# Memory attention on one core: the output product is copied by ScalarE, scaled and added by GpSimd, and VectorE's reciprocal moves into the next batch

## The chip, the cores and the metric

The kernel runs on one core of a Trainium2 chip. The metric is the device time of one execution in microseconds; of several executions the median counts.

## The reference

Two layers of attention and feed-forward are applied to `x`, 32 batches of 100 rows by 256. Only the first step, memory attention, is touched. For one batch it computes, with `ctx` the batch's memory of 1444 rows by 256 (keys and values alike):

```python
Q = layernorm(x) @ W_q.T
scores = coef * (Q @ ctx.T)
scores = scores - max(scores)
thr = top_k(scores, 54)[..., -1:]
att = softmax(where(scores < thr, -inf, scores))
x = x + (att @ ctx) @ W_o.T
```

The softmax's division by the row's sum is done last in the kernel: the product with `W_o` is scaled by one over the sum, row by row, and added to `x`.

## The kernel before, in words

The program is a sequence of blocks with a barrier behind each. `memory_attention` is the block in question. It handles the 32 batches one after the other; in it TensorE (PE), VectorE (DVE), ScalarE (ACT), GpSimd (POOL) and the queue of SyncE each run a program of their own, in a written order, and meet at semaphores. In the loops a turn handles one batch, and several batches are under way in it. With b the batch that VectorE searches, a turn is:

- PE (`turn`, L477 to L515 and L467): 24 transposes that turn the context of batch b+1 (`ctr`, L477); transposes of the weights of batch b-1 (`at`, L499); the scores of b+1 (L488); the mix of b-1, 48 matmuls over the context (`ov`, L510); the product with `W_o` (`y`, a part of the bank of `ov`, L515), which sets `y_full`; last a tiny matmul that counts the rows for which the short search does not do (`short_rows`, L467), for batch b. That one waits for VectorE's `short`.
- ACT (`turn`): copies of the turned context (L555), of the weights (L577, L579), `exp` of batch b (L570), a copy of the scores of b+1 out of PSUM (L561), a copy of the mix `oT` (L584), and a pass over the mask (L566).
- DVE (`choose`): 48 short `max` over pieces of the scores (L642), a reduction (L646), seven rounds of `max` and `match_replace` over the 384 candidates (L623 to L630), `short` (L649); then, as `between`, the residual of batch b-1 (L670): `X = y * rinv + X`, which reads `y` from PSUM and waits for `y_full`; then a copy of PE's count (L653) into SBUF, a load of it into a register and a branch (L654 to L659; one batch of 32 takes the long search over all scores); then the weights `att` with their row sum `esum` (L663), and the reciprocal `rinv` of that sum (L666), which waits for L663 to have ended.
- POOL: a copy of the queries of a batch into `qb` (L453).

`stand_alone` (L92) increments a semaphore by itself, as an instruction of the sequencer between two waits. The loops of DVE, ACT and POOL hold two batches, that of PE four; the first and last batches stand outside them. The order on each engine is that in which the code issues.

```python
            def choose(b, u, between=None):
                ...
                if between:
                    between()
                dve.wait_ge(short_full, b + 1)
                ch.link(dve.tensor_copy(count[:], short_sum))
```

Of the kernel before, what the change touches and what calls it, by code (L numbers as in the profile page):

```python
# [21 lines left out]
ALU = mybir.AluOpType  # L22
# [344 lines left out]
def memory_attention(g, t, w, ct_dram):  # L367
# [21 lines left out]
    nmax = g.sb("nmax", [S, 1])  # L389
    esum = g.sb("esum", [S, 1])  # L390
    rinv = [g.sb(f"rinv{u}", [S, 1]) for u in range(2)]
    mt = [g.sb(f"mask{u}", [S, L]) for u in range(2)]
    tr = [g.ps(f"ctr{r}", [P, KC, D]) for r in range(2)]
# [12 lines left out]
    at_full, at_free, pv_full, oT_ready = g.sem("at_full"), g.sem("at_free"), g.sem("pv_full"), g.sem("oT_ready")  # L406
    y_full, y_done = g.sem("y_full"), g.sem("y_done")
    ct_out = g.sem("ct_out")
# [4 lines left out]
    with nc.Block() as block:  # L413
# [36 lines left out]
        @block.gpsimd  # L450
        def _(pool):
            def copy_queries(i, u):
                pool.tensor_copy(qb[u][:], t["QT"][:, :, bass.ds((i * 2 + u) * S, S)]).then_inc(qb_full, 1)  # L453
            for u in range(2):
                copy_queries(0, u)
            with pool.Fori(1, PAIRS) as i:
                for u in range(2):

                    pool.wait_ge(s_full, i * 2 + u - 1)
                    copy_queries(i, u)  # L460

        @block.tensor
# [84 lines left out]
        def _(act):  # L547
# [34 lines left out]
            def copy_mix(b):  # L582
                act.wait_ge(pv_full, b + 1)
                act.activation(oT[:], ov[:, 0:KC * P].rearrange("p (k s) -> p k s", k=KC)[:, :, 0:S], ACT.Copy).then_inc(oT_ready, 1)  # L584

            for r in range(2):
                act.sem_inc(tr_free[r], 1)
            act.sem_inc(at_free, 2)
            act.sem_inc(att_ready, 2)
            def turn(b, i, u):  # L590
                copy_context(b + 1)

                copy_weights(b - 1, 1 - u)
                exps(b, u)
                copy_scores(b + 1, 1 - u)
                copy_mix(b - 1)
                look(b, i, u)

            copy_context(0, True)
# [4 lines left out]
            look(0, 0, 0)  # L604
            with act.Fori(0, PAIRS - 1) as i:
                for n in range(2):
                    turn(i * 2 + 1 + n, i + n, 1 - n)
            copy_weights(B - 2, 0)
            exps(B - 1, 1)
            copy_mix(B - 2)  # L610
            look(B - 1, PAIRS - 1, 1)
            copy_weights(B - 1, 1)
            copy_mix(B - 1)

        @block.vector
        def _(dve):
            ch = Chain(dve, chain, g.passed)
            SEARCH = 2 * ROUNDS - 1
            LINKS = 1 + SEARCH + 1 + SEARCH + 1

# [13 lines left out]

            def choose(b, u, between=None):


                ch.loop(b, 0, LINKS)
                dve.wait_ge(sb_full, b + 1)
                stand_alone(dve, g.passed)  # L640
                for n in range(CUTS):
                    dve.max(cand[:, n, :], sc[u][:, cuts[n]:cuts[n + 1]]).then_inc(cand_done, 1)  # L642

                dve.wait_ge(cand_done, b * CUTS + CUTS)
                stand_alone(dve, g.passed)
                ch.link(dve.tensor_reduce(eighth[:], cand[:, :, 7], AX.X, ALU.max))  # L646
                row = cand[:].rearrange("s n e -> s (n e)")
                search(row, row, negate_max)
                dve.tensor_tensor(short[:], eighth[:], top[:, CLIP_K - 1:CLIP_K], ALU.is_gt).then_inc(short_ready, 1)  # L649
                if between:  # L650
                    between()
                dve.wait_ge(short_full, b + 1)
                ch.link(dve.tensor_copy(count[:], short_sum))  # L653
                rows = dve.value_load(count[:].bitcast(U32), min_val=0, max_val=2 ** 31 - 1)  # L654
                n = ch.n
                with dve.If(rows > 0):
                    search(sc[u][:], work[:])
                with dve.Else():
                    dve.sem_inc(chain, SEARCH)  # L659
                ch.n = n + SEARCH  # L660
                dve.wait_ge(exp_done, b + 1)

                dve.scalar_tensor_tensor(out=att[:], in0=sc[u][:], scalar=top[:, CLIP_K - 1:CLIP_K], in1=att[:],  # L663
                                         op0=ALU.is_ge, op1=ALU.mult, accum_out=esum[:]).then_inc(att_ready, 1)
                dve.wait_ge(att_ready, b + 3)
                ch.link(dve.reciprocal(rinv[u][:], esum[:]))  # L666

            def residual(b, u):
                dve.wait_ge(y_full, b + 1)
                dve.scalar_tensor_tensor(out=t["X"][:, b, :], in0=y, scalar=rinv[u][:, 0:1], in1=t["X"][:, b, :],  # L670
                                         op0=ALU.mult, op1=ALU.add).then_inc(y_done, 1)

            dve.sem_inc(y_done, 1)
            choose(0, 0)
            choose(1, 1, lambda: residual(0, 0))
            with dve.Fori(1, PAIRS) as i:
                for u in range(2):
                    b = i * 2 + u
                    choose(b, u, lambda: residual(b - 1, 1 - u))
            residual(B - 1, 1)  # L680


# [1242 lines left out]
```

## Time and profile before

| what | us |
|---|---|
| median of 3 runs | 3417.67 (3413.49 to 3421.64) |
| the profiled execution's own time | 3419.28 |
| its span in the trace | 3417.5 |
| memory attention in it: first `max` of a batch to the last residual | 105.1 to 767.7 |
| start of the first and of the last `att` (L663) | 128.8 and 748.6 |

Of the profiled execution's 3419.28 us, 3417.5 are the span that the trace shows; what lies around it is 1.8 us. A row of the trace names the engine, the line of the kernel and the tiles it writes and reads; times are microseconds from the span's start. In brackets stands how long the engine was idle before, and what ended that. "PEld" is PE's loading of weights, "issue" is time in which the engine waited for nothing that the profile shows, and a name with a q is the engine's sequencer.

### The profile page before, as it was taken

To read this page: it belongs to the slowest core of one execution; us is meant where nothing else is said; L and a number is where in the kernel's file an instruction comes from. 1 tells how busy PE (TensorE), PEld (TensorE's weight loads), DVE (VectorE), ACT (ScalarE), POOL (GpSimd) and SP (SyncE) were. 2 spreads that over 40 slices of the span, in tenths; PEclk is the share of its full clock that TensorE was granted. 3 is DMA by queue.
4 is the path that set the end of the run, shared out by engine and by line. 5 is a ranking of instruction groups with operands and counts; after the bars stand their busy time and mean duration, and the time that the engine had idled before them with its cause. 6 is when DMAs were issued, how large, how long until landed. Compare 5 with 4: busy or idle time off the path is not lost. (4 is left out here: it accounts for less than half of the span.)

```text
span 3417.5 us, 79626 instructions
## 1 busy us (share of the span) xinstructions
PE 2946.6 (86%) x29357; PEld 1989.4 (58%) x29357; DVE 2056.1 (60%) x5803; ACT 1668.5 (49%) x2587; POOL 585.6 (17%) x650
## 2 busy tenths in 40 slices
PE   4798879885999995899999999999999999999537
PEld 3466556662666663566666666666666666666414
DVE  3577787863354545656565656666666666666366
ACT  2444434432243433455555555555555555555447
POOL 0000000000000002323232313232323222231000
PEclk7899989976999997999999999999999999999869
DMA  2544534511001014444444444444444444443201
GB/s 61 206 186 178 194 124 185 187 66 52 16 28 30 28 30 114 121 122 107 118 103 111 112 108 110 112 111 109 120 107 122 107 122 107 122 107 88 65 21 37
DMA packets 116607, 354.73 MB, mean 104 GB/s; under 512 B 11916, under 2 KB 43544, under 8 KB 108184
## 3 DMA queue, kind: packets, MB, share of 16 engines
q1 hardware_dynamic: 116376, 351.20, 36.6%
q8 instruction: 200, 3.28, 0.4%
q14 instruction: 31, 0.25, 0.0%
HBM read 142.22 MB, written 66.98 MB: 61 GB/s over the span
## 5 line engine op out<-in xcount | busy, mean ns | idle before, releaser
L1579 DVE TENSOR_REDUCE block_max<-front 100x1 f32<-100x512 f32 (+1 forms) x1536 | 944.5, 653 | 685.2 <-PE front L1349 683.6
L1507 ACT ACTIVATE probs<-hs 128x800 f32<-128x800 f32 (+1 forms) x768 | 635.2, 832 | 210.2 <-PE hs L1385 207.7
L1349 PE MATMUL front<-k_stack,hq_stack 96*100 96x512 bf16 (+1 forms) x1536 | 511.9, 381 | 67.1 <-DVE block_max L1579 51.2
L1556 POOL TENSOR_TENSOR k_rest<-k_rest,k_parts 128x512 f32<-128x512 f32 (+1 forms) x192 | 215.3, 1122 | 1224.1 <-ACT k_parts L1488 1222.9
L1385 PEld LDWEIGHTS hs<-hq_stack,k_stack 99*128 99x128 bf16 x6144 | 362.6, 99 | 90.8 <-issue 5.5
L1385 PE MATMUL hs<-hq_stack,k_stack 99*128 99x100 bf16 x6144 | 405.9, 208 | 1.5 <-issue 1.0
L1337 PE MATMUL front<-wvT,hctxT 128*128 128x256 f32 x1536 | 384.2, 394 | 5.6 <-ACT k_rest L1486 2.9
L1332 PE MATMUL front<-hctxT,wkT 128*128 128x512 f32 (+1 forms) x768 | 357.0, 589 | 17.6 <-DMA hctxT<-context_turned 15.9
L1401 PE MATMUL hacc<-probs,values 128*17 128x100 f32 x12288 | 345.2, 253 | 1.7 <-ACT probs L1507 0.9
L1337 PEld LDWEIGHTS front<-wvT,hctxT 128*128 128x128 f32 x1536 | 279.2, 191 | 106.0 <-DVE block_max L1579 53.1
L1349 PEld LDWEIGHTS front<-k_stack,hq_stack 96*100 96x100 bf16 x1536 | 172.2, 125 | 251.1 <-issue 123.1
L1401 PEld LDWEIGHTS hacc<-probs,values 128*17 128x17 f32 x12288 | 251.5, 98 | 92.2 <-issue 85.8
L1492 ACT ACTIVATE values<-front 128x512 f32<-128x512 f32 x192 | 114.6, 597 | 310.7 <-PE front L1337 310.7
L1486 ACT ACTIVATE k_rest<-front,bk 128x512 f32<-128x512 f32 (+1 forms) x192 | 127.0, 661 | 209.1 <-PE front L1332 201.9
L871 PE MATMUL ey<-W,hT 128*100 128x256 f32 x1024 | 226.4, 380 | 0.0
L1561 POOL TENSOR_TENSOR k_parts<-k_rest,k_parts 128x512 bf16<-128x512 f32 (+1 forms) x192 | 212.2, 1105 | 15.4
L510 PEld LDWEIGHTS ov<-attT,ctx 128*128 128x128 f32 (+1 forms) x1536 | 193.1, 200 | 22.3 <-issue 11.5
L510 PE MATMUL ov<-attT,ctx 128*128 128x100 f32 (+1 forms) x1536 | 202.8, 289 | 1.3 <-ACT attT L579 1.3
L861 PE MATMUL up<-XNT,W 128*128 (+1 forms) x512 | 184.5, 507 | 16.9 <-ACT hT L933 10.6
L871 PEld LDWEIGHTS ey<-W,hT 128*100 128x100 f32 x1024 | 169.5, 167 | 49.7 <-issue 1.4
L1332 PEld LDWEIGHTS front<-hctxT,wkT 128*128 128x128 f32 x768 | 133.0, 193 | 106.0 <-issue 102.4
L642 DVE MAX8 candidates<-scores 100x8 f32<-100x30 f32 (+1 forms) x1536 | 143.1, 180 | 62.7 <-ACT scores L561 46.9
(267 smaller groups left out, 3264.6 us busy)
## 6 DMA issues: line engine op xcount, KB each, us to landing
k_stack<-k_parts SPq DMA_DIRECT2D x384, 361.0 KB, 6.9
context_turned<-ctxT SPq DMA_DIRECT2D x32, 1444.0 KB, 5.8
hctxT<-context_turned SPq DMA_DIRECT2D x32, 1444.0 KB, 11.2
ctx<-in_ctx_dram SPq DMA_DIRECT2D x32, 1408.0 KB
mask<-in_mask_BxSxS_ff_dram SPq DMA_DIRECT2D x32, 564.1 KB
q_stacks<-q_stackT SPq DMA_DIRECT2D x32, 300.0 KB, 2.6
hq_stack<-q_stacks SPq DMA_DIRECT2D x64, 150.0 KB, 2.2
W<-in_L_ffn_w_dram SPq DMA_DIRECT2D x4, 1024.0 KB
```

The costliest lines, as they stand in the source:

```text
L510: last = pe.matmul(ov[:, k * P:k * P + S], C[u][0:WIDTH[j], j, k * P:(k + 1) * P], attT[0:WIDTH[j], j, :], start=(j == 0), stop=(j == CHUN ...
L861: last = pe.matmul(up[n % UR][:, 0:GT], t["W1"][:, k, c, f * P:(f + 1) * P], t["XNT"][:, c, bass.ds(gi * GT, GT)], start=(c == 0), stop=(c ...
L871: last = pe.matmul(yp[m % YR][0:S, 0:D], hT[:, k, f, j * S:(j + 1) * S], t["W2"][:, k, f, :], start=(f == 0), stop=(f == FC - 1))
L1332: last = pe.matmul(r[:, 0:m], t["wkT"][:, kk, k * P:(k + 1) * P], CT[1 - u if ahead else u][:, kk, c:c + m], start=(kk == 0), stop=(kk == ...
L1337: last = pe.matmul(r[:, (j % 2) * D:(j % 2 + 1) * D], CT[1 - u if ahead else u][:, kk, j * P:(j + 1) * P], t["wvT"][:, kk, :], start=(kk = ...
L1349: last = pe.matmul(r[0:S, 0:m], QS[u][0:STACK, h, :], KS[u][0:STACK, h, c:c + m], start=True, stop=not masked)
L1385: last = pe.matmul(dst, KSF[u][:, c:c + P], QS[u][:, f * HH + h, :], start=True, stop=not masked)
L1401: last = pe.matmul(acc[z:z + VW, (a // 4) * S:(a // 4 + 1) * S], V[u][:, j, a, :], pr[v % PRS][:, h // HQ, (h % HQ) * S:(h % HQ + 1) * S], ...
L1507: act.activation(pr[v % PRS][0:WIDTH[j], :, :], sc[v % 2][0:WIDTH[j], :, 0:HQ * S], ACT.Exp).then_inc(e_done, 1)
L1556: pool.tensor_tensor(rest, rest, kparts[:, 0, k, c:c + z], ALU.subtract).then_inc(mid_done, 1)
L1561: pool.tensor_tensor(kparts[:, 2, k, c:c + z], rest, kparts[:, 1, k, c:c + z], ALU.subtract).then_inc(split_done, 1)
L1579: dve.tensor_reduce(bmax[:, h, n:n + 1], r[0:S, 0:BLOCKS[n][1]], AX.X, ALU.max).then_inc(free[i % RING], 1)
```

## The change

ScalarE copies `y` to a buffer in SBUF (`yb`, two of them) at the end of its turn, `copy_y`; that copy, and no longer VectorE's residual, frees the bank of `ov` for PE (`y_done`). GpSimd takes the scaling by `rinv` and the addition to `X`, as two instructions (`residual`), behind the copy of the queries of four batches later in its program. VectorE loses the residual; its reciprocal of batch b-1 stands behind the 48 `max` of batch b (`invert`), with `esum` in two buffers. Two more batches of DVE and two of ACT stand outside the loops, and one pair of POOL's.

```diff
-    esum = g.sb("esum", [S, 1])
+    esum = [g.sb(f"esum{u}", [S, 1]) for u in range(2)]
     rinv = [g.sb(f"rinv{u}", [S, 1]) for u in range(2)]
+    yb = [g.sb(f"y_rows{u}", [S, D]) for u in range(2)]
...
+            def residual(b, u):
+                pool.wait_ge(y_done, b + 2)
+                stand_alone(pool, g.passed)
+                pool.wait_ge(rinv_done, b + 1)
+                stand_alone(pool, g.passed)
+                pool.tensor_scalar(yb[u][:], yb[u][:], rinv[u][:, 0:1], None, ALU.mult).then_inc(added, 1)
+                pool.wait_ge(added, b * 2 + 1)
+                pool.tensor_tensor(t["X"][:, b, :], yb[u][:], t["X"][:, b, :], ALU.add).then_inc(added, 1)
+
             for u in range(2):
                 copy_queries(0, u)
-            with pool.Fori(1, PAIRS) as i:
+            for u in range(2):
+                pool.wait_ge(s_full, u + 1)
+                copy_queries(1, u)
+            with pool.Fori(2, PAIRS) as i:
                 for u in range(2):
 
                     pool.wait_ge(s_full, i * 2 + u - 1)
                     copy_queries(i, u)
+                    residual(i * 2 + u - 4, u)
+            for b in range(B - 4, B):
+                residual(b, b % 2)
...
+            def copy_y(b, u, again=True):
+                act.wait_ge(y_full, b + 1)
+                if again:
+                    stand_alone(act, g.passed)
+                    act.wait_ge(added, b * 2 - 2)
+                act.activation(yb[u][:], y, ACT.Copy).then_inc(y_done, 1)
+
...
-            def turn(b, i, u):
+            def turn(b, i, u, again=True):
                 copy_context(b + 1)
 
                 copy_weights(b - 1, 1 - u)
...
                 copy_scores(b + 1, 1 - u)
                 copy_mix(b - 1)
                 look(b, i, u)
+                copy_y(b - 1, 1 - u, again)
...
-            LINKS = 1 + SEARCH + 1 + SEARCH + 1
+            LINKS = 1 + SEARCH + 1 + SEARCH
...
-            def choose(b, u, between=None):
+            def invert(b, u, again=True):
+
+                if again is None:
+                    return
+                dve.wait_ge(att_ready, b + 3)
+                stand_alone(dve, g.passed)
+                if again:
+                    dve.wait_ge(added, b * 2 - 2)
+                dve.reciprocal(rinv[u][:], esum[u][:]).then_inc(rinv_done, 1)
+
+            def choose(b, u, again=True):
...
                     dve.max(cand[:, n, :], sc[u][:, cuts[n]:cuts[n + 1]]).then_inc(cand_done, 1)
 
+                invert(b - 1, 1 - u, again)
                 dve.wait_ge(cand_done, b * CUTS + CUTS)
...
-                if between:
-                    between()
                 dve.wait_ge(short_full, b + 1)
...
-                                         op0=ALU.is_ge, op1=ALU.mult, accum_out=esum[:]).then_inc(att_ready, 1)
-                dve.wait_ge(att_ready, b + 3)
-                ch.link(dve.reciprocal(rinv[u][:], esum[:]))
-
-            def residual(b, u):
-                dve.wait_ge(y_full, b + 1)
-                dve.scalar_tensor_tensor(out=t["X"][:, b, :], in0=y, scalar=rinv[u][:, 0:1], in1=t["X"][:, b, :],
-                                         op0=ALU.mult, op1=ALU.add).then_inc(y_done, 1)
+                                         op0=ALU.is_ge, op1=ALU.mult, accum_out=esum[u][:]).then_inc(att_ready, 1)
 
             dve.sem_inc(y_done, 1)
-            choose(0, 0)
-            choose(1, 1, lambda: residual(0, 0))
-            with dve.Fori(1, PAIRS) as i:
+            choose(0, 0, None)
+            choose(1, 1, False)
+            choose(2, 0, False)
+            choose(3, 1)
+            with dve.Fori(2, PAIRS) as i:
                 for u in range(2):
-                    b = i * 2 + u
-                    choose(b, u, lambda: residual(b - 1, 1 - u))
-            residual(B - 1, 1)
+                    choose(i * 2 + u, u)
+            invert(B - 1, 1)
```

Three places in the order of instructions follow; a row has the line, the operation, the tiles and in brackets the semaphores waited for ("topk_chain" is VectorE's own). "ISA" and "REGISTER_ALU" are the sequencer's.

VectorE, in its loop, from `att` of one batch to the reduction of the next; before, with its lines:

```order
L663 SCALAR_TENSOR_TENSOR att,esum<-scores,top,att 100x1444 [waits exp_done]
L665 REGISTER_ALU
L666 RECIPROCAL rinv<-esum 100x1 [waits att_ready]
L80 REGISTER_ALU
L639 REGISTER_ALU [waits topk_chain]
L642 MAX candidates<-scores 100x8 [waits scores_copied]
L642 MAX candidates<-scores 100x8 x47
L644 ISA
L646 TENSOR_REDUCE eighth<-candidates 100x1 [waits cand_done]
```

The same place in the changed kernel, with its lines (L700 is `att`, L680 the `max`, L671 the reciprocal):

```order
L700 SCALAR_TENSOR_TENSOR att,esum<-scores,top,att 100x1444 [waits exp_done]
L680 MAX candidates<-scores 100x8 [waits scores_copied]
L680 MAX candidates<-scores 100x8 x47
L667 REGISTER_ALU
L670 ISA [waits att_ready]
L671 RECIPROCAL rinv<-esum 100x1 [waits scaled_added]
L683 ISA
L685 TENSOR_REDUCE eighth<-candidates 100x1 [waits cand_done]
```

The reciprocal, with the waits for `att` and for itself, has left the place between `att` and the first `max`, and stands behind the 48 `max`, ahead of the wait for them.

VectorE, in its loop, from `short` to the copy of PE's count; before:

```order
L649 TENSOR_TENSOR short<-eighth,top 100x1 [waits topk_chain]
L670 ISA [waits y_full]
L670 SCALAR_TENSOR_TENSOR X<-ov,rinv,X 100x256
L653 COPY short_rows<-at 1x1 [waits short_full]
```

The changed kernel there:

```order
L688 TENSOR_TENSOR short<-eighth,top 100x1 [waits topk_chain]
L690 COPY short_rows<-at 1x1 [waits short_full]
L80 REGISTER_ALU
L691 TENSOR_LOAD short_rows [waits topk_chain]
```

The residual and its wait for `y_full` are gone from between the two.

GpSimd, one batch of its loop in the changed kernel; before, the loop held the wait for the scores and the copy of the queries alone:

```order
L454 ISA [waits scores_full]
L454 COPY qb<-QT 128x200
L456 REGISTER_ALU
L458 REGISTER_ALU [waits y_done]
L460 ISA [waits rinv_done]
L460 TENSOR_SCALAR y_rows<-y_rows,rinv 100x256
L461 ISA
L462 ISA [waits scaled_added]
L462 TENSOR_TENSOR X<-y_rows,X 100x256
```

The scaling and the addition have come behind the copy, each with its wait.

## Rows read from the trace of the kernel before

**Rows 1.** Who waited for whom, 105 to 770 us: total us, times, longest.

```profile
PE at L467 <- DVE short L649: 25.0, 22, 1.8
DVE X L670 <- PE ov L515: 24.0, 9, 16.8
...
DVE candidates L642 <- DVE rinv L666: 15.8, 31, 0.8
```

**Rows 2.** Timeline of DVE, one turn: start, us, engine, line, operation, count.

```profile
380.00 1.72 DVE L663 SCALAR_TENSOR_TENSOR att<-scores,top,att 100x1444 f32<-100x1444 f32 x1 [1.08 <-DVEq L659]
...
382.64 4.47 DVE L642 MAX8 candidates<-scores 100x8 f32<-100x30 f32 x48 [0.71 <-DVE rinv L666]
...
397.37 0.16 DVE L649 TENSOR_TENSOR short<-eighth,top 100x1 f32<-100x1 f32 x1
397.54 0.48 DVE L670 SCALAR_TENSOR_TENSOR X<-ov,rinv,X 100x256 f32 x1
397.94 0.14 DVE L653 COPY short_rows<-at 1x1 f32<-1x1 f32 x1
399.15 1.72 DVE L663 SCALAR_TENSOR_TENSOR att<-scores,top,att 100x1444 f32<-100x1444 f32 x1 [1.08 <-DVEq L659]
...
401.42 1.74 DVE L642 MAX8 candidates<-scores 100x8 f32<-100x30 f32 x18 [0.34 <-DVE rinv L666]
```

**Rows 3.** Timeline of PE: a loop's end, then one turn from count to count.

```profile
358.83 0.19 PE L467 MATMUL at<-ones,short 100*1 100x1 f32 x2 [1.30 <-DVE short L649]
359.43 2.91 PE L477 MATMUL ctr<-ident,ctx 128*128 128x128 f32 x12 [0.41 <-issue]
...
378.15 0.19 PE L467 MATMUL at<-ones,short 100*1 100x1 f32 x2
...
394.89 1.11 PE L515 MATMUL ov<-o0T,oT 128*100 128x256 f32 x4 [0.42 <-ACT oT L584]
397.59 0.19 PE L467 MATMUL at<-ones,short 100*1 100x1 f32 x2 [1.58 <-DVE short L649]
```

**Rows 4.** Windows: stretch, length, busy us of PE, PEld, DVE, ACT, POOL, PEclk, DMA share, GB/s.

```profile
359.40:364.40 5.00, 4.94 (x25) 3.89 (x26) 3.64 (x23) 3.00 (x6) 0.00 (x0) 0.68 0.71 269
```

**Rows 5.** Groups by line, 105 to 770 us: busy us, mean ns, idle before.

```profile
L666 DVE RECIPROCAL rinv<-esum 100x1 f32<-100x1 f32 x32 | 5.2, 164 | 1.1
```

**Rows 6.** Timeline of batch 0, the one without a residual ahead of the copy.

```profile
126.70 0.19 PE L467 MATMUL at<-ones,short 100*1 100x1 f32 x2
...
126.93 0.14 DVE L653 COPY short_rows<-at 1x1 f32<-1x1 f32 x1 [7.00 <-PE at L467]
...
128.82 1.72 DVE L663 SCALAR_TENSOR_TENSOR att<-scores,top,att 100x1444 f32<-100x1444 f32 x1 [1.75 <-DVEq L659]
```

**Rows 7.** Timeline of ACT and PE at the end of a turn.

```profile
376.73 0.34 ACT L584 ACTIVATE oT<-ov 128x200 f32<-128x200 f32 x1 [4.47 <-PE ov L510]
...
376.96 1.40 ACT L566 ACTIVATE mask<-mask 100x1444 f32<-100x1444 f32 x1
377.12 1.11 PE L515 MATMUL ov<-o0T,oT 128*100 128x256 f32 x4 [0.42 <-ACT oT L584]
...
378.25 0.19 ACT L566 ACTIVATION_READ_ACCUMULATOR mask<-mask  x1
```

**Rows 8.** Groups of POOL by line and form, the whole span.

```profile
L1556 POOL TENSOR_TENSOR k_rest<-k_rest,k_parts 128x512 f32<-128x512 f32 x128 | 152.3, 1190 | 1157.5 <-ACT k_parts L1488 1156.9 <-POOL k_parts L1561 0.5
...
L1559 POOL CAST k_parts<-k_rest 128x512 bf16<-128x512 f32 x128 | 78.0, 609 | 21.4 <-POOL k_rest L1556 21.4
L1556 POOL TENSOR_TENSOR k_rest<-k_rest,k_parts 128x420 f32<-128x420 f32 x64 | 63.0, 984 | 66.7 <-ACT k_parts L1488 66.0 <-POOL k_parts L1561 0.7
```

**Rows 9.** Instructions of L1630, in a later stage: ns min/median/max.

```profile
L1630 DVE TENSOR_TENSOR ho<-ho,bo_row x32: 425/1193/1195, 1489.5 to 3217.6; 100x256 f32<-100x256 f32 x32
```

**Rows 10.** Timelines of DVE, then of POOL, around one of them.

```profile
1723.11 1.19 DVE L1630 TENSOR_TENSOR ho<-ho,bo_row 100x256 f32<-100x256 f32 x1
...
1722.86 1.17 POOL L1556 TENSOR_TENSOR k_rest<-k_rest,k_parts 128x512 f32<-128x512 f32 x1 [1.37 <-ACT k_parts L1488]
```

More of the change, by code:

```diff
@@ L406, in memory_attention @@
     at_full, at_free, pv_full, oT_ready = g.sem("at_full"), g.sem("at_free"), g.sem("pv_full"), g.sem("oT_ready")
-    y_full, y_done = g.sem("y_full"), g.sem("y_done")
+    y_full, y_done, added, rinv_done = g.sem("y_full"), g.sem("y_done"), g.sem("scaled_added"), g.sem("rinv_done")
     ct_out = g.sem("ct_out")
@@ L604, in _ @@
             look(0, 0, 0)
-            with act.Fori(0, PAIRS - 1) as i:
+            for n in range(2):
+                turn(1 + n, n, 1 - n, False)
+            with act.Fori(1, PAIRS - 1) as i:
                 for n in range(2):
@@ L611, in _ @@
             look(B - 1, PAIRS - 1, 1)
+            copy_y(B - 2, 0)
             copy_weights(B - 1, 1)
             copy_mix(B - 1)
+            copy_y(B - 1, 1)
         @block.vector
```

## The prediction

> **What bounds the kernel now.** Only memory attention is touched, so I read that stage. First the waits: who stood still for whom [rows 1]. PE waited for VectorE's `short` in 22 turns, 25.0 us together; VectorE waited for PE's `y` 9 times, 24.0 us, of which 16.8 is the one wait at the stage's end and 7.2 lie in eight turns. So VectorE sets the pace in most turns, and PE is close behind. Second, the timeline of VectorE [rows 2]: from `att` to `att` it is never idle for long. The turn from 380.00 to 399.15 takes 19.15. Behind `att` stand the reciprocal and a gap of 0.71 ahead of the first `max`; in the next turn, without a loop's end, that gap is 0.34, so that turn's own length is 0.37 less, 18.78. The mean is 18.97. Third, PE's side [rows 3]: from the end of one count, 378.34, PE works without waiting for VectorE to the end of `y`, 396.00, and a count takes 0.12 more past the overlap: 17.78. It then waits 1.58, up to the count at 397.59. Each fourth turn its loop's branch adds 0.41, so PE's own mean is 17.88.
>
> Where VectorE waits for `y`, PE has been slow just before. At 359.43, after it had stood idle for 1.30 and 0.41 [rows 3], the granted clock is 0.68 over 5 us [rows 4]: a part of the context's transposes ran at 1.2 GHz, not 2.4.
>
> **The change, part by part.**
>
> *The reciprocal leaves the link from `att` to the first `max`.* The gaps ahead of the `max` are 15.8 us in 31 turns [rows 1], the reciprocal is 5.2 and its own gap 1.1 [rows 5]: 22.1, or 0.71 a turn. In the new order nothing stands between `att` and the `max` but waits that were met long ago, so the sequencer can have the `max` ready while `att` runs its 1.72. The row for that is the residual: its `y_full` had long come, and it starts at 397.54, when `short` (397.37 and 0.16) ends [rows 2]. I take the whole 0.71. The other end: only the reciprocal and its gap go, 6.3 / 31 = 0.20 (a rival below).
>
> *The reciprocal behind the 48 `max`.* It costs between 0 (it hides in the wait for the last `max`) and 0.30 (its 0.164 [rows 5] and as much again for two sequencer steps). The 48 `max` start every 0.093 us (4.47 / 48, [rows 2]), so a short instruction partly overlaps; I take 0.14.
>
> *The residual leaves VectorE.* It lasts 0.48 but lay beside the way of `short` through PE's count and back. The copy came at 397.94, 0.40 behind the residual's start, and in batch 0, which has no residual there, it came 126.93 - 126.70 = 0.23 after the start of PE's count [rows 6]. PE starts the count at 397.59 [rows 3], 0.06 behind the end of `short`, so the copy can come 0.29 behind `short`, not 0.41: 0.12 a turn. Bounds 0 and 0.17. In a turn where `y` comes last, PE's count is early and the residual's 0.40 itself goes, but for a tenth: some 0.3.
>
> VectorE's own turn is then 18.97 - 0.71 + 0.14 - 0.12 = 18.28. PE's 17.78, or 18.19 at its loop's end, stay under that: PE waits 0.50, or 0.09. With no wait of 1.3 left I expect fewer falls of the clock.
>
> *ScalarE's copy of `y`.* The pass over the mask stands ahead of it: 376.96 to the end of its accumulator at 378.44, 0.21 behind the end of `y`, 377.12 + 1.11 = 378.23 [rows 7]. A copy of 128x200 out of PSUM takes 0.34 there; for 256 columns I take 0.39, and it ends 0.64 behind `y`. PE needs the bank again for the mix, some 10 us later (`at` and the scores lie between), and ScalarE's next copy of a turned context waits for PE's transposes, 0.7 behind the end of the count. So it costs nothing; uncovered it would be 0.39 a turn.
>
> *GpSimd's two instructions.* No row has them. The cast of 512 columns takes 0.609, the two-input addition 1.190, and 0.984 for 420 [rows 8]: for 256 columns I estimate 0.40 for the scaling and 0.62 for the addition (0.984 less 164 columns at (1.190 - 0.984) / 92). Between dependent ones lies 0.17 (21.4 / 128). With 0.3 for two waits ahead, the scaling runs from 0.94 to 1.34 behind the end of `y` and the addition from 1.51 to 2.13. Queued behind them is only the copy of the next queries, which has a turn's time; who waits for `added` does so a turn or more later.
>
> But they meet `att`. In a later stage VectorE's L1630, a two-input addition in SBUF of 256 columns, takes 0.425 at the least and 1.193 at the median of 32 [rows 9]. In the one at 1723.11 GpSimd's addition had begun at 1722.86 and ended at 1724.03; L1630 ended at 1724.30 [rows 10]. It lost 0.77, so it got on 0.15 ahead of the other's end. `att` too has two SBUF inputs. After the change it falls due 0.06 + 0.23 + 0.14 + 1.08 = 1.51 behind `short` [rows 2, 6], and `y` ends 0.50 ahead of `short`: 2.0 behind `y`, while the addition ends at 2.13. Less the 0.15, nothing is lost in these turns. Each fourth turn, without PE's slack, `att` falls due at 1.6, just behind the addition's start at 1.51, and loses 2.13 - 0.15 - 1.6 = 0.38, at most 0.47 had it come with the start; I take 0.47, a mean of 0.12 a turn. Bounds: 0 and 0.62, the whole addition in every turn.
>
> The Trainium skill, "SBUF — State Buffer", section "Who interferes with whom", says that a VectorE instruction with two SBUF inputs contends with a GpSimd instruction that reads SBUF, and that the one that started first keeps the shared ports to its end, the other waiting in full. By that rule of the Trainium skill L1630 should have lost the 0.92 from 1723.11 to 1724.03; the row shows 0.77. By the Trainium skill's rule each fourth `att` would lose 0.62 and the others some 0.06, which makes 29 x 0.20 = 5.8 in place of the 3.5 that stands in my sum, and a time 2.3 longer.
>
> *Ends.* Two more batches of VectorE run outside the loop; batch 0 took 1.75 from copy to `att` there, loop turns 1.08 [rows 2, 6]: 1.0 for both. At the stage's end `y` goes through ScalarE and GpSimd, 0.64 - 0.21 + 0.3 + 0.40 + 0.17 + 0.62 = 1.9 instead of 0.48: 1.4. These two cost 2.4.
>
> **The sum.** In the first and the last turn PE has other work, and VectorE waits; I give these 0.3 each, 0.6. The other 29 (the long search among them) gain 18.97 - 18.28 = 0.69: 20.0. Of the 7.2 us of waits for `y`, I count half as gone: 3.6. Together 24.2. Less the meeting with GpSimd, 29 x 0.12 = 3.5, and the ends, 2.4: 18.3. From the profiled execution's 3419.28 that leaves 3401.0. That execution is 1.6 above the median of the runs; by the median, 3417.67, it is **3399**.
>
> **The rivals.**
>
> *No meeting.* If GpSimd's addition ends before `att`, or begins behind it, nothing is lost: 24.2 - 2.4 = 21.8, 3396. For it: most turns stand near that already. Against: the fourth turns, where `att` and the addition fall together. Chance 0.20.
>
> *Every `att` meets the whole addition.* If GpSimd's answer is some 0.4 us later than I estimate, the addition has just begun when `att` is due in every turn, and each loses up to 0.62: 29 x 0.62 = 18.0, a gain of 24.2 - 18.0 - 2.4 = 3.8, 3414. For it: the operations have no row, and 0.4 in 2.13 is not much. Against: a late `att` gives PE time to be ahead in the next turn. By the Trainium skill's rule above it is the price of one whole GpSimd instruction. Chance 0.15.
>
> *The gap stays.* If the sequencer issues the `max` only when `att` has ended, the link loses 0.20 and not 0.71: 29 x (0.20 + 0.12 - 0.14) = 5.2, with 0.6 and 1.8 of the waits 7.6, less 2.4 about 5, 3412. Then PE has its slack, and GpSimd is done before `att`. Against it stands the residual's start [rows 2]. Chance 0.08.
>
> *Slower: GpSimd's pair holds VectorE.* If `att` falls due just as the scaling begins, and the addition follows without letting `att` in between, each turn loses 0.40 + 0.17 + 0.62 = 1.19: 29 x 1.19 = 34.5 against 24.2 - 2.4, 12.7 slower, 3430. It decides from the point where the scaling begins some 1.0 later than the 0.94 I estimate. Against it: the 0.17 between the two. Chance 0.07. Something in later stages or none of these, near no change: 0.05.
>
> **How the numbers follow.** My forecast, 3399, has 0.45. About 0.2%, 6.8 us, is what a measurement of this kernel can tell from no change. Forecast and first rival lie beyond it, 0.65, and with some of the second and third, which shade into the forecast, faster has 0.74; within 0.2% 0.18 (what is left of these, and the rest), slower 0.08. The range reaches down to no meeting and a free reciprocal (21.8 + 29 x 0.14 = 25.9, and the ends for less: 3390) and up to the second rival: 3390 to 3415. Outside lie the slower rival and part of the rest.
>
> **What would show it.** Right: the `max` within 0.1 of the end of `att`; the reduction about 0.14 later behind the last `max`; the count's copy 0.29 behind `short`; `att` to `att` 18.3 to 18.6 in most turns, and PE's wait for `short` near 0.5. The meeting shows as an L700 longer than 1.72, in some turns, with GpSimd's addition under it. Wrong: `max` 0.3 or more behind `att` (third rival), L700 at 2.3 in every turn (second) or 2.9 (slower), PE waiting for `y_done`, or ScalarE's context copies later behind the count.

## The result and the profile after

The changed kernel takes 3383.47 us in the median of 4 runs (3380.33 to 3391.2), against 3416.32 (3413.49 to 3421.64, 4 runs) before. The ratio is 0.9905, 95% interval 0.9884 to 0.9927: faster by 32.9 us, where 18.3 was forecast, and below the range given. The profiled execution took 3381.71, its span 3379.9, that is 37.6 less than before. Of the five executions of e2 below, one, at 3627.75 us and a lower granted clock (0.81 against 0.95), is left out of its ratio; the other four lie between 3386.21 and 3390.72.

Where that lies, from `att` to `att` in the two traces:

| piece | before | after | gain |
|---|---|---|---|
| first `max` to first `att` | 23.7 | 23.4 | 0.3 |
| first turn | 20.73 | 20.49 | 0.2 |
| 28 ordinary turns, mean | 19.14 | 18.10 | 29.1 in all |
| the turn with the long search | 42.66 | 41.81 | 0.9 |
| last turn | 20.42 | 17.94 | 2.5 |
| last `att` to the next stage's first statistics (the tail) | 19.8 | 17.5 | 2.3 |
| memory attention | 663.2 | 628.0 | 35.2 |

The first `max` also came 2.1 earlier, at 103.0 instead of 105.1. That is not the change's: over the eleven profiled executions of this study it lies between 103.0 and 109.1 in no order of the kernels. So "the stage" below is the time from the first `max` to the next stage's first statistics.

The waits of the changed kernel, 103 to 731 us (total us, times, longest), against [rows 1]:

```profile
DVE short_rows L690 <- PE at L483: 20.8, 32, 6.8
...
PE at L483 <- DVE short L688: 3.6, 4, 2.0
```

PE hardly waits for `short` any more: 3.6 us in four waits instead of 25.0 in 22. VectorE's wait is now the count's way through PE, at least 0.28 in each of 32 turns. VectorE over one turn, against [rows 2] (start, us, engine, line, operation; in brackets the idle time before):

```profile
328.22 1.72 DVE L700 SCALAR_TENSOR_TENSOR att<-scores,top,att 100x1444 f32<-100x1444 f32 x1 [1.08 <-DVEq L696]
329.87 0.08 DVE L700 DVE_READ_ACCUMULATOR att<-scores,top,att 100x1 f32 x1
329.87 4.47 DVE L680 MAX8 candidates<-scores 100x8 f32<-100x30 f32 x48
334.25 0.14 DVE L671 RECIPROCAL rinv<-esum 100x1 f32<-100x1 f32 x1
334.48 0.24 DVE L685 TENSOR_REDUCE eighth<-candidates 100x1 f32<-100x48 f32 x1
...
344.48 0.16 DVE L688 TENSOR_TENSOR short<-eighth,top 100x1 f32<-100x1 f32 x1
344.92 0.15 DVE L690 COPY short_rows<-at 1x1 f32<-1x1 f32 x1 [0.28 <-PE at L483]
346.14 1.72 DVE L700 SCALAR_TENSOR_TENSOR att<-scores,top,att 100x1444 f32<-100x1444 f32 x1 [1.08 <-DVEq L696]
```

The first `max` starts at 329.87, together with the reading of `att`'s accumulator and 0.07 before `att` is over: 1.65 behind `att`'s start, where it was 2.64 or 2.26 before. The reciprocal starts at 334.25 while the last `max` still runs (329.87 + 4.47 = 334.34), and the reduction comes 0.14 behind that `max`, as it did before. The count's copy comes 0.28 behind the end of `short`. From `att` to `att` it is 17.92, in 19 of the 28 turns 17.92 to 17.96.

PE at the end of the same turn, against [rows 3]:

```profile
343.51 1.11 PE L531 MATMUL ov<-o0T,oT 128*100 128x256 f32 x4 [0.43 <-ACT oT L600]
344.69 0.19 PE L483 MATMUL at<-ones,short 100*1 100x1 f32 x2
345.29 1.09 PE L493 MATMUL ctr<-ident,ctx 128*128 128x128 f32 x8 [0.41 <-issue]
```

`y` ends at 344.62, `short` at 344.64: the two engines arrive together. The 0.41 of PE's loop end, which used to vanish in its wait, now shows: these turns take 18.26, 0.33 more. So PE has 0.08 left in the others.

ScalarE's copy of `y`, then GpSimd's pair in two turns, an early one and the two typical ones around 328 and 346, with the early `att`:

```profile
326.78 0.19 ACT L582 ACTIVATION_READ_ACCUMULATOR mask<-mask  x1
326.94 0.38 ACT L607 ACTIVATE y_rows<-ov 100x256 f32<-100x256 f32 x1
```

```profile
200.74 0.92 POOL L460 TENSOR_SCALAR y_rows<-y_rows,rinv 100x256 f32<-100x256 f32 x1 [7.72 <-ACT y_rows L607]
201.84 0.72 POOL L462 TENSOR_TENSOR X<-y_rows,X 100x256 f32 x1 [0.18 <-POOL y_rows L460]
...
327.75 0.92 POOL L460 TENSOR_SCALAR y_rows<-y_rows,rinv 100x256 f32<-100x256 f32 x1 [7.86 <-ACT y_rows L607]
328.86 1.67 POOL L462 TENSOR_TENSOR X<-y_rows,X 100x256 f32 x1 [0.18 <-POOL y_rows L460]
...
345.50 0.92 POOL L460 TENSOR_SCALAR y_rows<-y_rows,rinv 100x256 f32<-100x256 f32 x1 [7.72 <-ACT y_rows L607]
346.60 1.85 POOL L462 TENSOR_TENSOR X<-y_rows,X 100x256 f32 x1 [0.18 <-POOL y_rows L460]
```

```profile
201.94 2.14 DVE L700 SCALAR_TENSOR_TENSOR att<-scores,top,att 100x1444 f32<-100x1444 f32 x1 [1.10 <-DVEq L696]
```

In the early turn the addition had begun when `att` fell due, and had 201.84 + 0.72 - 201.94 = 0.62 to go: `att` took 2.14, 0.42 more than its 1.72. That happens in three turns (2.07, 1.97, 2.14). From the fifth turn on, `att` comes first. Then it keeps its 1.72, and the addition is the one that is held, 1.67 and 1.85 long instead of 0.72, to 0.59 behind the end of `att` (330.53 against 329.94). Nobody waits for it.

The end of the stage, PE: first the kernel before, then the changed one.

```profile
733.03 11.31 PE L510 MATMUL ov<-attT,ctx 128*128 128x100 f32 x48 [0.64 <-ACT attT L579]
...
753.45 11.31 PE L510 MATMUL ov<-attT,ctx 128*128 128x100 f32 x48 [0.64 <-ACT attT L579]
```

```profile
700.13 8.43 PE L526 MATMUL ov<-attT,ctx 128*128 128x100 f32 x48 [0.64 <-ACT attT L595]
...
718.43 7.87 PE L526 MATMUL ov<-attT,ctx 128*128 128x100 f32 x48 [0.64 <-ACT attT L595]
```

These are the mixes of the last two batches; in the middle of the stage one takes 6.0. The windows over them, before and then after (length, busy us of PE, PEld, DVE, ACT, POOL, PEclk, DMA share, GB/s):

```profile
730.00:746.00 16.00, 14.93 (x63) 13.27 (x64) 12.66 (x71) 4.68 (x8) 0.00 (x0) 0.50 0.00 0
750.00:768.00 18.00, 15.79 (x64) 13.35 (x64) 0.95 (x4) 1.89 (x5) 0.00 (x0) 0.50 0.00 1
```

```profile
700.00:708.60 8.60, 8.43 (x48) 7.89 (x48) 7.19 (x36) 1.58 (x3) 0.00 (x0) 0.70 0.00 0
712.00:715.30 3.30, 0.19 (x2) 0.09 (x2) 1.92 (x4) 0.00 (x0) 0.90 (x2) 0.50 0.00 0
718.00:726.50 8.50, 7.87 (x48) 7.41 (x48) 0.00 (x0) 0.54 (x3) 0.00 (x0) 0.76 0.00 0
```

Before, the whole end ran at the lower of the clock's two levels, 1.2 GHz (0.50); after, a part of each mix ran at 2.4 GHz. In the last turn before, PE's count came so late that its copy was 2.03 behind `short`, where 0.40 is usual and 0.28 stands after: that is 1.6 of the last turn's 2.5, and the rest is the shorter turn of VectorE. In the tail the mix and `y` take 4.4 less, and the longer way of `y` through ScalarE and GpSimd takes 2.0 of that back. So the clock's share at the end is some 6.0 (an estimate from these rows), which no step of the prediction had.

### The profile page after: what moved, and what is told of

Same layout as the page of the kernel before. It is cut to its first block and busy times, and to the rows that moved or that the text cites. A ratio compares the mean times of both kernels' runs of the same rounds, so it can differ in the third digit from the quotient of the medians.

```text
span 3379.9 us, 79750 instructions
## 1 busy us (share of the span) xinstructions
PE 2927.4 (87%) x29357; PEld 1972.4 (58%) x29357; DVE 2037.6 (60%) x5771; ACT 1679.5 (50%) x2619; POOL 665.7 (20%) x714
## 5 line engine op out<-in xcount | busy, mean ns | idle before, releaser
L1363 PE MATMUL front<-hctxT,wkT 128*128 128x512 f32 (+1 forms) x768 | 356.8, 588 | 17.9 <-DMA hctxT<-context_turned 16.1
L526 PEld LDWEIGHTS ov<-attT,ctx 128*128 128x128 f32 (+1 forms) x1536 | 187.3, 195 | 21.9 <-issue 10.6
L892 PE MATMUL up<-XNT,W 128*128 (+1 forms) x512 | 184.7, 507 | 16.4 <-ACT hT L964 10.6
L680 DVE MAX8 candidates<-scores 100x8 f32<-100x30 f32 (+1 forms) x1536 | 143.0, 174 | 46.3 <-ACT scores L577 46.3
```

The source lines that it names most:

```text
L526: last = pe.matmul(ov[:, k * P:k * P + S], C[u][0:WIDTH[j], j, k * P:(k + 1) * P], attT[0:WIDTH[j], j, :], start=(j == 0), stop=(j == CHUN ...
L892: last = pe.matmul(up[n % UR][:, 0:GT], t["W1"][:, k, c, f * P:(f + 1) * P], t["XNT"][:, c, bass.ds(gi * GT, GT)], start=(c == 0), stop=(c ...
L1363: last = pe.matmul(r[:, 0:m], t["wkT"][:, kk, k * P:(k + 1) * P], CT[1 - u if ahead else u][:, kk, c:c + m], start=(kk == 0), stop=(kk == ...
```

## The experiments

The theory after the result was that the link from `att` to the first `max` carries nearly all of it; the rivals were that taking the residual off VectorE does (its 0.48, and no wait for `y`), that a good part is TensorE's clock at the stage's end, and that the meeting of GpSimd's instructions with `att` takes much back. Ratios are against runs of the kernel before on the same chip.

| kernel | median, us | ratio (95%) | stage, us | usual turn |
|---|---|---|---|---|
| changed | 3383.47 | 0.9905 (0.9884 to 0.9927) | 628.0 | 17.93 |
| e1: reciprocal put back | 3409.29 | 0.9973 (0.9963 to 0.9983) | 652.6 | 18.47 and 18.97 |
| e2: reciprocal alone moved | 3388.96 | 0.9911 (0.9897 to 0.9926) | 629.5 | 18.16 |
| e5: ScalarE scales | 3384.97 | 0.9899 (0.9885 to 0.9914) | 627.0 | 17.94 |
| e6: GpSimd's pair in mid-search | 3382.65 | 0.9894 (0.9878 to 0.9911) | 627.7 | 17.93 |
| e4: GpSimd, a long addition more | 3424.87 | 1.0036 (1.0017 to 1.0055) | 670.3 | 18.6 to 20.6 |
| e4b: GpSimd, a long copy more | 3404.74 | 0.9957 (0.9941 to 0.9972) | 649.6 | 18.2 to 19.1 |
| e10: GpSimd, a long scaling more | 3392.26 | 0.9916 (0.99 to 0.9933) | 640.2 | 17.9 to 18.5 |
| e7: changed, PE kept busy at the end | 3383.22 | 0.9891 (0.9876 to 0.9906) | 630.1 | 17.93 |
| e9: before, PE kept busy at the end | 3415.55 | 0.9989 (0.998 to 0.9998) | 658.3 | 18.79 and 19.15 |

### The reciprocal, back and alone

e1 is the changed kernel with the reciprocal behind `att` again:

```diff
-                invert(b - 1, 1 - u, again)
                 dve.wait_ge(cand_done, b * CUTS + CUTS)
...
                                          op0=ALU.is_ge, op1=ALU.mult, accum_out=esum[u][:]).then_inc(att_ready, 1)
+                invert(b, u, again)
```

> The changed kernel with the reciprocal put back behind att, ahead of the next batch's max; the residual stays on ScalarE and GpSimd. Link theory (the gain sits in the first max starting with the end of att): att to att goes from 17.93 back up by 0.80, to 18.7, the first max comes 0.5 (0.9 at the loop's end) behind att, and the time is 3405 to 3413, so most of the gain of 33 is lost. Residual theory (the gain sits in VectorE no longer running the residual and waiting for y): 3384 to 3389. Both: PE's wait for short grows to about 0.8 under the link theory, and the clock falls in the last two turns come back.

e2 is the kernel before with only the reciprocal moved; the residual stays on VectorE, with a wait for `rinv` ahead of it:

```diff
+                if between:
+                    invert(b - 1, 1 - u)
                 dve.wait_ge(cand_done, b * CUTS + CUTS)
...
-                dve.wait_ge(att_ready, b + 3)
-                ch.link(dve.reciprocal(rinv[u][:], esum[:]))
...
             def residual(b, u):
+                dve.wait_ge(rinv_done, b + 1)
+                stand_alone(dve, g.passed)
                 dve.wait_ge(y_full, b + 1)
```

> The kernel before with the reciprocal alone moved behind the 48 max of the next batch; the residual stays on VectorE. Link theory: VectorE's own turn 18.97 - 0.80 = 18.2, each fourth turn some 0.4 longer since y comes late and the residual stands between, so 18.3 on the mean against 18.0 to 18.1 of the changed kernel: 3388 to 3394. Residual theory: 3410 to 3416. The search of 10.12 from reduction to short stays if its 0.12 hangs on the residual's code, or becomes 10.00 if it hangs on the reciprocal's place.

Both executions by piece, as in the table of the result:

| piece | before | changed | e2 | e1 |
|---|---|---|---|---|
| first `max` to first `att` | 23.7 | 23.4 | 21.0 | 24.0 |
| first turn | 20.73 | 20.49 | 20.72 | 20.52 |
| 28 ordinary turns, all | 535.9 | 506.8 | 511.6 | 529.9 |
| the turn with the long search | 42.66 | 41.81 | 42.04 | 42.35 |
| last turn and tail | 40.2 | 35.4 | 34.2 | 35.9 |
| memory attention | 663.2 | 628.0 | 629.5 | 652.6 |

In the ordinary turns, where the mechanism is, the reciprocal alone brings 24.3 of the 29.1, and all the rest without it 6.0; on top of the moved reciprocal the residual's move is worth 4.8. The link theory holds in both; the residual as the main source falls. The whole stage doesn't show these shares: by it e2 gains 33.7 of the 35.2 and e1 10.6. But e2 takes 2.7 less ahead of the first `att`, where its edit changes nothing (e4b takes 21.6 there), and both gain at the end as the changed kernel does, 6.0 and 4.3, with PE's last two mixes at 10.45 and 8.33 in e2 and at 8.43 and 7.79 in e1. Of the medians' gains, 32.9 in the changed kernel and 30.1 in e2, the intervals overlap, so the residual's part is seen in the turns alone.

Around `att`, e1 shows the two gaps come back (VectorE's timeline):

```profile
337.19 1.72 DVE L699 SCALAR_TENSOR_TENSOR att<-scores,top,att 100x1444 f32<-100x1444 f32 x1 [1.08 <-DVEq L695]
338.84 0.08 DVE L699 DVE_READ_ACCUMULATOR att<-scores,top,att 100x1 f32 x1
339.14 0.16 DVE L671 RECIPROCAL rinv<-esum 100x1 f32<-100x1 f32 x1 [0.23 <-DVE att L699]
339.74 4.47 DVE L680 MAX8 candidates<-scores 100x8 f32<-100x30 f32 x48 [0.43 <-issue]
```

The reciprocal itself is 0.16; the `max` comes 2.55 behind `att`'s start instead of 1.65, so it took 0.90 with it at the loop's end (0.52 in the turns between, 2.17 instead of 1.65), most of it the two gaps. In e2 the same place looks as in the changed kernel, with the residual still there:

```profile
328.61 0.16 DVE L656 TENSOR_TENSOR short<-eighth,top 100x1 f32<-100x1 f32 x1
328.88 0.48 DVE L677 SCALAR_TENSOR_TENSOR X<-ov,rinv,X 100x256 f32 x1
329.28 0.14 DVE L660 COPY short_rows<-at 1x1 f32<-1x1 f32 x1
330.50 1.72 DVE L670 SCALAR_TENSOR_TENSOR att<-scores,top,att 100x1444 f32<-100x1444 f32 x1 [1.08 <-DVEq L666]
332.14 0.08 DVE L670 DVE_READ_ACCUMULATOR att<-scores,top,att 100x1 f32 x1
332.14 4.47 DVE L647 MAX8 candidates<-scores 100x8 f32<-100x30 f32 x48
```

The copy is 0.51 behind `short` here, 0.10 later than before (0.41), because of the wait added ahead of the residual; against the changed kernel's 0.28 that is the 0.23 by which its turn is longer (18.16 and 17.93). One part of e1's expectation missed: the clock at the end did not fall back to the kernel before's, the last turn took 18.47 and the tail 17.4.

A third piece was in no theory. From the reduction to `short` it is 10.11 in the turn of [rows 2] and 10.00 after. In that turn one of the rounds started its `match_replace` 0.82 behind the start of its `max`, all others 0.71:

```profile
395.08 0.56 DVE L628 MAX8 top<-candidates 100x8 f32<-100x384 f32 x1
395.90 0.09 DVE L630 MATCH_VALUE_LOAD candidates<-top,candidates 100x8 f32 x1 [0.26 <-DVE top L628]
```

In the turns between, `nmax` was late by 0.13 instead. Both delays are gone in the changed kernel and in e2; in e1 every second turn has one, ahead of one `max`, which starts 0.82 behind the `match_replace` before it and not 0.69:

```profile
314.87 0.56 DVE L656 MAX8 top<-candidates 100x8 f32<-100x384 f32 x1 [0.27 <-DVE candidates L658]
```

What makes them is open; they are worth some 0.12 a turn.

### GpSimd's pair: shorter, and out of the way

e5 lets ScalarE scale in its copy, so that GpSimd only adds:

```diff
-                pool.tensor_scalar(yb[u][:], yb[u][:], rinv[u][:, 0:1], None, ALU.mult).then_inc(added, 1)
...
-                act.activation(yb[u][:], y, ACT.Copy).then_inc(y_done, 1)
+                act.activation(yb[u][:], y, ACT.Copy, scale=rinv[u][:, 0:1]).then_inc(y_done, 1)
```

> The changed kernel, with ScalarE scaling by rinv in its copy of y, and GpSimd only adding. Link theory, with GpSimd's work beside the path: the same turn of 17.93, no long att in turns 2 to 4 (1.2 us), and 1.1 less at the stage's end: 3380 to 3384. If GpSimd's scaling were on the path or held VectorE: 10 or more below the changed kernel.

e6 holds GpSimd's pair until the first round of a later search is over:

```diff
+                if late:
+                    pool.wait_ge(nmax_ready, b + 3)
+                    stand_alone(pool, g.passed)
                 pool.wait_ge(rinv_done, b + 1)
```

> The changed kernel, with GpSimd's pair for batch b held back until VectorE has the row maximum of batch b+2, so that it lies under the search and never under att. Theory that the meeting costs nothing in the changed kernel but in turns 2 to 4: att 1.72 in every turn, turn 17.93, 3381 to 3385, the same as the changed kernel. If the addition under att slowed anything else: 5 or more below it. If waits of ScalarE or VectorE for the late addition matter: above 3388.

Both take the changed kernel's time; e5 came out 1.0 above the range it was given, though the long `att` of turns 2 to 4 were gone and its tail was 1.1 shorter, as expected. In e6 the meeting is gone (the instructions of its `att`: ns min/median/max):

```profile
L703 DVE SCALAR_TENSOR_TENSOR att<-scores,top,att x32: 1721/1723/1726, 129.3 to 716.0; 100x1444 f32<-100x1444 f32 x32
```

Its second to fifth turns take 18.21, 18.20, 17.95 and 18.24, in the changed kernel 18.21, 18.56, 18.20 and 18.36: the meeting costs 0.7 in the whole stage.

### GpSimd's pair: longer

Three kernels put an extra instruction ahead of each addition, on top of e5; its result is read by nothing. e4 an addition of 1024 columns, e4b a copy of 2048, e10 a multiplication of 1024 by a value per partition:

```diff
+                pool.wait_ge(dummy, b + 1)
+                stand_alone(pool, g.passed)
+                pool.tensor_tensor(t["XNT"][0:S, 0, 0:1024], t["XNT"][0:S, 0, 1024:2048], t["XNT"][0:S, 1, 0:1024], ALU.add).then_inc(dummy, 1)
                 pool.tensor_tensor(t["X"][:, b, :], yb[u][:], t["X"][:, b, :], ALU.add).then_inc(added, 1)
```

```diff
+                pool.tensor_copy(t["XNT"][0:S, 0, 0:2048], t["XNT"][0:S, 1, 0:2048]).then_inc(dummy, 1)
```

```diff
+                pool.tensor_scalar(t["XNT"][0:S, 0, 0:1024], t["XNT"][0:S, 1, 0:1024], t["XNT"][0:S, 1, 1024:1025], None, ALU.mult).then_inc(dummy, 1)
```

> The kernel of e5_act_scale with one more GpSimd instruction ahead of each addition, a two-input addition of 1024 columns of a tile that this stage no longer uses: extra work, the output unchanged. Port theory (att waits for a GpSimd instruction that was under way first, but for its last 0.2): the extra one runs from about 1.0 to 3.2 behind y, over att's start; att takes 2.4 to 2.6, not 1.72, the turn becomes 18.6 to 18.7 and the time 3399 to 3406. If att is not held: 1.72 in every turn, and 3380 to 3385.

> As e4_gpsimd_two_inputs, but the extra GpSimd instruction is a copy of 2048 columns, one SBUF input instead of two, of a similar length (about 1.9): extra work, the output unchanged. If any GpSimd instruction that reads SBUF holds att until it is nearly done: att 2.3 to 2.9 in most turns, the turn 18.5 or more, 3396 to 3415. If only one with two inputs does, as the scaling under att in the changed kernel suggests: att 1.72 in every turn and 3382 to 3387.

> As the kernel with ScalarE's scaling in the copy, but GpSimd runs an extra multiplication of 1024 columns by a value per partition ahead of each addition (one input in SBUF, its result is read by nothing). Question: why did the changed kernel's own scaling, with some 0.44 us to go when `att` began, not lengthen `att`, when a one-input copy with a time d to go lengthened it by d - 0.2? Theory A: a multiplication by a value per partition does not hold `att` at all: `att` 1.72 in every turn, the turns 18.1 in the mean, 3383 to 3388. Theory B: it holds it as the copy does, but its reads end earlier, so `att` is longer by d less some fixed part of 0.45 to 0.9, in every turn where d is over that: with an extra instruction of 1.6 to 3.2 us from y + 0.9 on, `att` 2.0 to 3.4, 3390 to 3420. Theory C: it holds it by d - 0.2, as the copy: then the changed kernel's `att` of 1.72 stays unexplained.

e4 came out above its expectation, and slower than the kernel before. `att` takes 2.4 to 3.5, not 2.4 to 2.6, and PE's transposes of the weights now wait for it, in 21 waits instead of 3, as here:

```profile
382.10 2.08 PE L516 MATMUL at<-ident,att 100*128 100x100 f32 x12 [1.10 <-DVE att L703]
```

The mean turn is 19.26, 1.16 over the changed kernel's, and the mean `att` of these turns is 1.09 longer: the delay enters the turn whole, and is not made up by PE being ready earlier. That PE's waits make `y` and the next extra addition later, and so `att` longer than expected, is argued only. Only half of the slower rival shows here: `att` waits for the one GpSimd instruction that is under way, and then goes ahead of the next, which is the one held (the addition behind the extra one takes 2.15 instead of 0.72).

In e4b a one-input copy (GpSimd's row) holds `att` (VectorE's) as well:

```profile
333.22 1.90 POOL L461 COPY XNT<-XNT 100x2048 f32<-100x2048 f32 x1 [7.75 <-ACT y_rows L610]
```

```profile
334.18 2.44 DVE L703 SCALAR_TENSOR_TENSOR att<-scores,top,att 100x1444 f32<-100x1444 f32 x1 [1.08 <-DVEq L699]
```

The copy had 335.12 - 334.18 = 0.94 to go and `att` took 0.72 more: again the rest of the instruction less some 0.2. My theory that only a two-input instruction on GpSimd matters fell. The Trainium skill, "SBUF — State Buffer", section "Who interferes with whom", has it that a GpSimd instruction need only read SBUF to contend with a two-input one of VectorE; e4b's rows agree, save that `att` gets on 0.2 before the copy's end; those of e10, next, agree in the multiplication's first part only, and there the measurement decides.

Then the changed kernel's own scaling should have held `att`: at 328.22 it had 327.75 + 0.92 - 328.22 = 0.45 to go, and `att` took 1.72. e10 shows why it didn't. GpSimd, then VectorE, in two turns:

```profile
317.76 2.84 POOL L461 TENSOR_SCALAR XNT<-XNT 100x1024 f32<-100x1024 f32 x1 [7.74 <-ACT y_rows L610]
...
373.14 2.85 POOL L461 TENSOR_SCALAR XNT<-XNT 100x1024 f32<-100x1024 f32 x1 [7.87 <-ACT y_rows L610]
```

```profile
318.94 1.72 DVE L703 SCALAR_TENSOR_TENSOR att<-scores,top,att 100x1444 f32<-100x1444 f32 x1 [1.08 <-DVEq L699]
...
373.51 2.26 DVE L703 SCALAR_TENSOR_TENSOR att<-scores,top,att 100x1444 f32<-100x1444 f32 x1 [1.08 <-DVEq L699]
```

With 1.66 still to go (320.60 - 318.94) `att` is not held at all; with 2.48 to go it takes 0.54 more. The other turns lie on the same line: 0.23 more with 2.17 to go, 0.09 with 2.03, nothing with 1.91. So this instruction holds `att` in its first 0.9 only, the last 1.94 of it are free: theory B in kind, though the free part is larger than the 0.45 to 0.9 written there. By the same share, 0.9 / 2.84, the changed kernel's scaling would hold `att` for some 0.3 (an estimate), and `att` came 0.39 to 0.67 behind its start.

### TensorE's clock at the stage's end

e7 (changed) and e9 (before) give PE 28 transposes more ahead of the weights' transposes of each of the last two batches; nothing reads their results:

```diff
+            def keep_busy():
+                for r in range(2):
+                    pe.wait_ge(tr_free[r], B * (TT // 2) + 1)
+                for n in range(28):
+                    pe.transpose(tr[n % 2][:, 0, 0:P], C[CS - 1][:, 0, 0:P], t["ident"][:])
+
+            keep_busy()
             turn_weights(B - 2, CS - 2)
             mix(B - 2, CS - 2)
             short_rows(B - 1)
+            keep_busy()
             turn_weights(B - 1, CS - 1)
```

> The changed kernel with 28 transposes more on PE ahead of each of the last two groups of weight transposes, where PE stands idle for 3.05 before att; nothing reads them, the output is unchanged. Clock theory (the last two mixes took 8.43 and 7.87, not 6.01, since PE had stood idle): mixes of 6.0 to 6.5, the last turn unchanged at 17.9, the stretch from the last att to the next stage 14.5 to 15.5 instead of 17.47: 2 to 3 less, 3379 to 3382. If the clock does not follow PE's idle time: 17.4 and 3382 to 3385.

> The kernel before with the same extra transposes ahead of the last two groups. Clock theory: the last two mixes of 11.31 become 6.0 to 7, the last turn 18.8 instead of 20.42, the stretch behind the last att 14.5 to 16 instead of 19.79: 5 to 7 less than the kernel before. That would show that a part of the changed kernel's gain (2.5 in the last turn and 2.3 behind it) is the clock at the stage's end and not the order on VectorE. Otherwise: no change.

In e9 the two mixes run at the upper level (PE's timeline):

```profile
736.07 6.11 PE L510 MATMUL ov<-attT,ctx 128*128 128x100 f32 x48 [0.64 <-ACT attT L587]
...
755.69 6.11 PE L510 MATMUL ov<-attT,ctx 128*128 128x100 f32 x48 [0.64 <-ACT attT L587]
```

The last turn falls from 20.42 to 18.79 and the tail from 19.8 to 15.2, together 6.2. The whole stage is 4.9 shorter, mainly as one turn on the way took 0.9 more than in the kernel before, and the median 3.6 (0.9989, 0.998 to 0.9998), less than the 5 to 7 expected. So the end gains by the clock alone, without any change of the searches, about what the clock gave the changed kernel there (6.0, of which the longer way of `y` takes 2.0). In e7 the mixes shorten to 6.11 too, but the last turn stays (17.93) and the tail is 17.8: the second filler ran at the lower level, 6.16 long, and made the last weights' transposes late. The expected gain in the tail missed. Why the clock at the end is higher in the changed kernel than before stays open. That PE stands still for less there doesn't explain it: its gaps are 3.05, 2.01 and 3.05 instead of 1.31, 3.16 and 3.45, no less in sum, and e1 has the shorter mixes with gaps of 1.64, 3.05, 2.18 and 3.05.

No version beat the changed kernel by more than the intervals: e5, e6 and e7 are the same within them.

## Why the prediction was wrong, step by step

The direction, the main mechanism and the engine were right; the gain was too small. The largest miss is the term for VectorE's own turn; three more terms of the sum were mis-sized, one of them with the wrong sign, and the clock at the stage's end was in none.

- **VectorE's own turn, "18.97 - 0.71 + 0.14 - 0.12 = 18.28".** Measured 17.93. The link gave 0.80, not 0.71 (mean of 0.99 with and 0.61 without a loop's end): I had the `max` start at the end of `att`, and it starts 0.07 before. The reciprocal behind the 48 `max` costs nothing where 0.14 stood; it begins under the last `max`, the lower bound that I had named and not taken. The copy came 0.28 behind `short`, 0.29 forecast: right. The search's 0.12 was not foreseen. Over 28 turns and the long search this term gave 1.04 x 28 + 0.85 = 30.0 instead of 20.0: 10.0 of the 16.9 by which the stage's 35.2 exceeds the 18.3. The waits, the meeting and the batches outside the loop, below, take 0.5 back together, where 0.9 was forecast.
- **"PE's 17.78, or 18.19 ... stay under that: PE waits 0.50, or 0.09".** With a turn of 17.93 they don't: PE has 0.08 left, and its loop's end costs 0.33 in each fourth turn.
- **"Of the 7.2 us of waits for `y`, I count half as gone: 3.6".** Mis-sized. Past the usual 0.41, late counts cost 3.9 in the ordinary turns before; past the usual 0.28 they cost 3.1 now (four loop ends of 0.32, and 1.79 in the turn behind the long search): 0.8 gained.
- **The meeting, "29 x 0.12 = 3.5".** Failed in its place: it was to strike each fourth turn, and strikes three early ones, for 0.7 (e6). With PE level, `y` ends with `short` and not 0.50 before it; the scaling takes 0.92, not 0.40; so the addition falls due behind `att` and waits. That is the rival "no meeting", by its second way ("begins behind it"). The price of one meeting, the rest of the addition less 0.15, was right to 0.05: 0.42 for 0.62. By the Trainium skill's rule, as the prediction drew it, that `att` would have lost 0.62 whole; the rows show 0.42. (In the prediction's price by that rule, its own figures make 2.13 - 2.01 = 0.12 for the turns between, where it has 0.06.)
- **The ends, "These two cost 2.4".** Wrong in sign. The path of `y` through ScalarE and GpSimd did lengthen the tail (3.2 from the end of `y` to the next stage's statistics, 1.2 before), and batches 2 and 3 outside the loop cost 0.28 each, 0.6 for both, instead of 1.0 (by the prediction's own rows, 1.75 and 1.08, it would have been 1.3). But the mixes ran 11.31 before and 8.43 and 7.87 after, and with `y` (2.03 and 1.11) the tail is 2.3 shorter and the last turn 2.5, where 0.3 stood. The rows of PE in that stretch, at 0.50 throughout, were in the trace; the prediction read the clock only in mid-stage [rows 4].
- **ScalarE's copy at no cost:** right, 0.38 long, beginning 0.19 behind `y`.
- **The rivals:** "the gap stays", "every `att` meets the whole addition" and "GpSimd's pair holds VectorE" are excluded by the rows of `max` and `att` above.

## What to carry to other kernels

A short instruction that waited for its predecessor on the same engine cost the gaps on both sides of it: here 0.16 of work held 0.80 of a turn in the mean, and moving it behind work that doesn't depend on it was worth 24 of the 29 us in the ordinary turns, while taking 0.48 of work off the engine was worth 5. Price a move by the start-to-start distance of its neighbours, take the neighbour's overlap as the likely case where a row shows one, and compare the new turn with the next engine's own before counting slack. Read the first and last turns by themselves, clock included: the end of this stage gained 4.8 us, and the clock, which no term of the sum had, gave more than that by itself.

## What was not expected of the hardware

- VectorE's `max` begins with the reading of the two-input instruction's accumulator, 0.07 before that instruction's recorded end, and the reciprocal 0.09 before the end of the last `max`.
- GpSimd's multiplication of 100x256 by a value per partition takes 0.92, its two-input addition of the same size 0.72; for 1024 columns the multiplication takes 2.84, and holds VectorE's two-input instruction in its first 0.9 only. A copy and an addition hold it up to 0.2 before their end.
- The other way round, VectorE's `att` holds GpSimd's addition until 0.59 behind its own end.
